# First loads reordered with waits of their own, the second weights loaded in the first stage, and the bf16 identity made at the MLP stage

**Trace summary.** How to read it: one execution, slowest core, us unless ns; L and a number is a source line. 1 busy time by engine, 2 the same in 40 slices (tenths; PEclk the granted TensorE clock), 3 DMA queues, 4 the chain that set the end, 5 groups by cost and what they waited for, 6 DMA issues and landing times. The chain is left out here.

```text
span 768.5 us, 13871 instructions
## 1 busy us (share of the span) xinstructions
PE 666.2 (87%) x4502; PEld 576.2 (75%) x4502; DVE 504.5 (66%) x1225; ACT 398.8 (52%) x1084; POOL 215.1 (28%) x394
## 2 busy tenths in 40 slices
PE   0898839988888889789999999999999999999554
PEld 0666638977777778669999889889888998998432
DVE  6499626656877777513334634367587768989996
ACT  2355216646776767633334332362576267557644
POOL 0278734434455444124432001000100011110111
PEclk9999969998999999999999999999999999999965
DMA  8000051230001000012000000000000000000001
GB/s 311 0 1 1 1 173 33 38 93 14 15 15 21 13 10 9 1 31 87 1 1 2 0 1 1 1 1 0 2 1 1 1 1 22 1 1 2 21 0 42
DMA packets 29879, 18.65 MB, mean 24 GB/s; under 512 B 23424, under 2 KB 27776, under 8 KB 29440
## 3 DMA queue, kind: packets, MB, share of 16 engines
q1 hardware_dynamic: 29824, 17.95, 8.1%
HBM read 16.37 MB, written 1.57 MB: 23 GB/s over the span
## 5 line engine op out<-in xcount | busy, mean ns | idle before, releaser
L527 PE MATMUL PS<-WD,G 128*128 128x192 f32 x960 | 164.4, 327 | 0.0
L527 PE MATMUL PS<-X,WU 128*128 128x512 f32 (+1 forms) x720 | 155.6, 368 | 4.2 <-DMA wg<-in_wg 2.9
L527 PEld LDWEIGHTS PS<-WD,G 128*128 128x128 f32 x960 | 155.8, 190 | 1.0
L1064 ACT ACTIVATE G<-PS,cols 128x512 f32<-128x512 f32 (+1 forms) x144 | 88.1, 616 | 124.2 <-PE PS L527 122.6
L527 PEld LDWEIGHTS PS<-X,WU 128*128 128x128 f32 x720 | 121.3, 190 | 28.7 <-ACT G L1064 3.6
L1035 ACT ACTIVATE E<-PS,nmC 128x128 f32<-128x128 f32 x192 | 66.9, 382 | 1.2 <-DVE nmC L1443 1.1
L1919 POOL TENSOR_TENSOR WU<-raw,WU 128x240 f32 (+1 forms) x32 | 37.0, 1157 | 86.8 <-ACT WU L943 86.8
L527 PE MATMUL PS<-cv,wpw 128*128 128x256 f32 x128 | 31.9, 406 | 20.7 <-POOL cv L1955 20.7
L1244 DVE SCALAR_TENSOR_TENSOR cv<-x,cols,cv 128x512 f32<-128x512 f32 x80 | 45.6, 642 | 4.8 <-ACT cv L953 4.8
L1244 DVE SCALAR_TENSOR_TENSOR H<-PS,comb,H 128x192 f32<-128x192 f32 x64 | 24.0, 410 | 37.6 <-PE PS L527 37.5
L527 PEld LDWEIGHTS PS<-cv,wpw 128*128 128x128 f32 x128 | 26.3, 206 | 26.5 <-issue 21.0
(11 more groups left out here) (259 smaller groups left out, 1388.6 us busy)
## 6 DMA issues: line engine op xcount, KB each, us to landing
raw<-in_w_ffn SPq DMA_DIRECT2D x32, 120.0 KB, 2.6
WD<-in_w_ffn SPq DMA_DIRECT2D x1, 2880.0 KB, 10.1
x<-in_x0b SPq DMA_DIRECT2D x1, 1572.0 KB, 8.2
rows<-in_rows SPq DMA_DIRECT2D x1, 1314.0 KB, 10.5
out<-H SPq DMA_DIRECT2D x3, 384.0 KB, 2.6
MIX<-in_w_in SPq DMA_DIRECT2D x1, 1024.0 KB, 5.0
x<-in_x1b SPq DMA_DIRECT2D x1, 786.0 KB, 10.1
x<-in_x0a SPq DMA_DIRECT2D x1, 524.0 KB, 3.3
```

The costliest lines, as they stand in the source:

```text
L527: return nc.tensor.matmul(o, l, r, start=start, stop=stop, **kw)
L1064: act.activation(q["G"][:, m, 0:size * T], up_bank(m)[:, 0:size * T], ACT.Gelu, bias=cols[:, HB + w * HCH + m:HB + w * HCH + m + 1]).then_ ...
```

**Timings so far.**

| what | value |
|---|---|
| time, median of 3 | 770.75 us (768.85 to 771.33) |
| the profiled execution's own time | 771.03 us |
| its span | 768.5 us |
| TensorE busy | 666.2 us (87%) |
| VectorE busy | 504.5 us (66%) |
| ScalarE busy | 398.8 us (52%) |
| GpSimd busy | 215.1 us (28%) |
| mean granted TensorE clock | 0.953 |

**Computes.**

```python
# 1. token layer
h = depthwise_conv7(x) + b_dw                # along the 256 rows
h = relu(w_pw @ h + b_pw); h = maxpool2(h)   # 256 -> 128 rows
y = real(fft2(h)); h = layernorm(y) * gamma + beta
# 2. attention, one head
h = h + attn(layernorm(h), Wq, Wk, Wv)
# 3. attention of 12 heads, MLP, 4 experts (top 2)
x = layernorm(h)
x = x + mha(ln1(x)); x = x + gelu(x @ mlp_w1) @ mlp_w2
h = h + x + moe(ln2(x))                      # exp_w1, exp_w2
# 4. WKV mixing; 5. a gated layer with quantised weights (bf16 here)
h = h + wkv_layer(layernorm(h)); h = h + bitlinear_ffn(layernorm(h))
```

**Patch.** Five things change. The three loads of `wpw` are issued ahead of the larger part of the input and have a semaphore of their own, `in_pw`, which TensorE waits for before its first matmul. `fd` and `fs` have the semaphore `in_dft`, waited for before the first Fourier transform. `rows` and `ident` alone remain on `in_A`, waited for by TensorE before its first transpose and by GpSimd before it first uses `gamma`. The load of `WD2` (2,880 KB) is issued behind the first stage's loads instead of behind the end of that stage. GpSimd makes `identb` at the start of the MLP stage instead of before everything else, and TensorE waits for it at its first use.

```diff
@@ -461,14 +461,14 @@
             load(A["x0"][:, 0:2], "x0a", "in_x0")
             load(A["x1"][:, 0:2], "x1a", "in_x0")
             load(cols[:, :], "cols", "in_x0")
+            sp.dma_start(A["wpw"][:, 0, 0:C], d["wpw"][:, 0, :]).then_inc(s["in_pw"], 16)
+            for p in range(2):
+                r = slice(64 * p, 64 * p + 64)
+                sp.dma_start(A["wpw"][r, 1 + p, 0:C], d["wpw"][r, 1, :]).then_inc(s["in_pw"], 16)
             load(A["x0"][:, 2:8], "x0b", "in_x")
             load(A["x1"][:, 2:8], "x1b", "in_x")
-            sp.dma_start(A["wpw"][:, 0, 0:C], d["wpw"][:, 0, :]).then_inc(s["in_A"], 16)
-            for p in range(2):
-                r = slice(64 * p, 64 * p + 64)
-                sp.dma_start(A["wpw"][r, 1 + p, 0:C], d["wpw"][r, 1, :]).then_inc(s["in_A"], 16)
-            load(A["fd"][:, :, :], "fd", "in_A")
-            load(A["fs"][:, :, :], "fs", "in_A")
+            load(A["fd"][:, :, :], "fd", "in_dft")
+            load(A["fs"][:, :, :], "fs", "in_dft")
             load(rows[:, :], "rows", "in_A")
             load(ident[:, :], "ident", "in_A")
 
@@ -477,14 +477,15 @@
                 sp.dma_start(Bm["wqk"][:, :, 128 * j:128 * j + 128], d[n][:, :, 0:128]).then_inc(s["in_B"], 16)
                 sp.dma_start(Bm["wqk"][:, :, 256 + 64 * j:320 + 64 * j], d[n][:, :, 128:C]).then_inc(s["in_B"], 16)
 
+            w_ffn = d["w_ffn"].rearrange("p (f n) -> p f n", f=NF)
+            sp.dma_start(WD2[:, :, :], w_ffn[:, :, 2 * HID:WEACH]).then_inc(s["in_D"], 16)
+
             def ended(k):
 
                 for n in ("pe", "act", "dve", "pool"):
                     sp.wait_ge(s["phase_" + n], k)
 
             ended(1)
-            w_ffn = d["w_ffn"].rearrange("p (f n) -> p f n", f=NF)
-            sp.dma_start(WD2[:, :, :], w_ffn[:, :, 2 * HID:WEACH]).then_inc(s["in_D"], 16)
 
             def load_piece(u):
 
@@ -543,6 +544,8 @@
                     last.then_inc(s["pointwise"], 1)
 
             def a_dft_c(u):
+                if u.lo == 0:
+                    pe.wait_ge(s["in_dft"], 16 * 2)
                 for p in range(2):
                     h = a["hT"][2 * u.slot + p]
                     after(pe, "relu", u, per=2, k=p + 1)
@@ -559,7 +562,7 @@
                     mm(PS[:, 6 + p, 0:C], a["fs"][:, 1, :], a["Z"][p][:, C:2 * C], False, True)\
                         .then_inc(s["dft_t"], 1)
 
-            pe.wait_ge(s["in_A"], 16 * 7)
+            pe.wait_ge(s["in_pw"], 16 * 3)
             pe.wait_ge(s["padded"], 9)
             pipelined(pe, B // 2, 2, 2, [(a_dft_c, 3), (a_pointwise, 2), (a_dft_t, 3)])
             m_ = Bm
@@ -568,6 +571,7 @@
                 after(pe, "b_normed", u)
                 if u.lo == 0:
                     pe.wait_ge(s["pooled"], B)
+                    pe.wait_ge(s["in_A"], 16 * 2)
                 after(pe, "b_zT", u, back=1)
                 pe.transpose(PS[:, 0, 0:128], m_["zn"][u.slot][:, 0:128], ident[:, :])
                 pe.transpose(PS[:, 0, 128:256], m_["zn"][u.slot][:, 128:256], ident[:, :]).then_inc(s["b_turned"], 1)
@@ -860,6 +864,7 @@
             def f_turn(b):
                 if b == 0:
                     pe.wait_ge(s["f_weights"], 2)
+                    pe.wait_ge(s["identb"], 1)
                     pe.wait_ge(s["padded"], 20)
                 issued["turn"] = b + 1
                 tb = f_bank(b, "turn").bitcast(BF16)
@@ -1911,8 +1916,6 @@
             pool.memset(magic[:, 1:2], MAGIC).then_inc(s["pool_const"], 1)
             pool.memset(minus1[:, :], -1.0).then_inc(s["pool_const"], 1)
             pool.wait_ge(s["pool_const"], 4)
-            pool.wait_ge(s["in_A"], 16 * 7)
-            pool.tensor_copy(identb[:, :], ident[:, :])
 
             def w_low(u):
                 after(pool, "w_hi", u)
@@ -1929,6 +1932,8 @@
                         .then_inc(s["a_rstd"], 1)
 
             def a_affine(u):
+                if u.lo == 0:
+                    pool.wait_ge(s["in_A"], 16 * 2)
                 for p in range(2):
                     i = 2 * u.slot + p
                     h = H[:, u.v + p * (B // 2), :]
@@ -2014,6 +2019,7 @@
             phase_end(pool, "pool", 3)
             q = D
 
+            pool.tensor_copy(identb[:, :], ident[:, :]).then_inc(s["identb"], 1)
             add_bias(0)
             copy_x(1)
             for n in "kvro":
```

**Effect.** New time over old: 0.9833, so faster.

| kernel | us, median | range | executions |
|---|---|---|---|
| before | 771.04 | 768.85 to 774.55 | 4 |
| after | 756.44 | 756.23 to 761.25 | 4 |

The ratio is 0.9833, with a 95% interval of 0.9801 to 0.9864, so the kernel after is 1.4 to 2.0% faster. The profiled execution after took 756.31 us with a span of 754.2 us, against 771.03 us with a span of 768.5 us before; the mean granted TensorE clock is 0.963 against 0.953.

The account below looks back on a forecast made before the run. The prediction took two starts, in the first and second stages, to be bounded by loads: 770.75 - 6.0 - 5.8 = 758.95, about 759.0 us, range 755.5 to 763.5.

Parts of the forecast that it names:

- the first start: First stage: GpSimd's adds start at 12.0 us, TensorE at 14.6 to 15 instead of 20.75; about 6.0 us gained.
- the second stage: Its start: without 2,880 KB ahead of the first small weights, queries are taken 6.2 to 6.6 us earlier; 5.8 us counted.
- the large load: The 2,880 KB load of second weights moves to about 12 to 24 us, when no engine waits for it.
- work that would compete: Second stage: a normalisation and two transposes done in the hole now compete, so 5.8 us counted of 6.2 to 6.6.
- The inputs were there in time: Rival, first stage: the large load holds up inputs, and a lower later clock eats the rest; 775 us, slower 0.02.
- The bf16 copy: The identity copy, moved to the later stage, costs GpSimd 0.29 us there, off the path.

**Why the prediction was right in its time and wrong in its terms.**

The time of 759.0 us lay 2.6 us above the measured median of 756.44 us, inside the range of 755.5 to 763.5. Over all three measurements of the changed kernel, its 11 times lie in two groups, four at 756.2 to 756.7 us and seven at 761.2 to 763.4 us, and the forecast stands between them. Of its two terms one was too large (6.0 us for the first start, of which 4.3 were there when the second stage began) and one too small (5.8 us for the second stage, which gave 8.0). That the sum came so close is in part luck: the two errors nearly cancel, and three of the four executions behind 756.44 us belong to the faster group, while a second measurement of the same kernel had a median of 762.31 us.

**The main cause is the second stage, and the step that named it was right.** The prediction said that ScalarE sits behind a small piece of weights that is queued behind 2,880 KB, and that the queries of the stage wait behind that piece in ScalarE's order. ScalarE's wait for the piece fell from 10.21 to 2.14 us. The second stage, from its first operation to the next stage's weights, fell from 58.3 to 50.3 us in the changed kernel; with the large load moved alone it was 50.3 us too and the kernel took 763.6 us against 770.5; with the load left where it was and all else changed, the stage stayed at 58.5 us and the kernel took 768.5 us.

**The size of that term was too small: 5.8 us was said, 8.0 us were measured.** The queries came 6.6 us earlier in the stage, as forecast, but the 0.8 us taken off for work that would compete were not lost, and 1.4 us more came behind it. With the hole (TensorE's wait of 7.5 us for the keys and queries), the first maximum of the scores came at 13.4 us of the stage and the second 4.5 us later; without it they came at 6.3 us and 3.4 us later, which is the stage's steady pace (109.22 and 113.75 us in the kernel with the start alone changed, whose stage starts at 95.8 us; 106.23 and 109.62 us in the kernel with the load alone moved, whose stage starts at 99.9 us). The likely cause of these 1.4 us is TensorE's clock behind the hole, by the traces alone, as no run set it apart. In the kernel before, the granted clock was 0.50 (1.2 GHz) when TensorE began again at 112.3 us; the four matmuls of the first scores took 1.22 us and the 12 of the next unit 2.45 us. Without the hole the clock was 1.00 at the same place (101.3 us in the changed kernel), and they took 0.71 and 1.50 us. That is 1.5 us together, an estimate of what the lower clock cost.

**The step that failed is the first start.** The prediction let GpSimd's adds run beside VectorE's taps for at most 0.9 us more than alone, put TensorE's first matmul at 14.6 to 15 us and took 6.0 us for it. The add did start early, at 11.88 us, but lasted 6.63 us where it had lasted 1.26 us, and ended 1.1 us behind VectorE's last tap of the second unit. The first matmul came at 19.34 us, 1.4 us earlier. The cause was shown by making VectorE wait until the add was done: the add then took 1.34 us and the first matmul came at 13.80 us, with the same loads in flight. The Trainium skill has this contention in "SBUF — State Buffer", section "Who interferes with whom": a VectorE instruction with both inputs in SBUF contends with a GpSimd instruction that reads SBUF, because the second input comes through the read interface they share. The traces agree that the two contend, 6.63 us against 1.34, and here the add was held up by all ten of VectorE's operations still to come.

**The start still gave 4.3 us by the end of the first stage, 2.9 of them by a way that was not forecast.** TensorE's first 16 matmuls took 5.28 us instead of 6.55, and the first Fourier transform 2.82 us instead of 4.54. Of the first 1.3 us the cause isn't shown: the last eight of the 16 took 1.89 us after, about the pace of the later units (3.62 us for 16), and the last seven took 2.59 us before, while the rows give a granted clock of 1.00 for both. For the transform the rows do show it. In the kernel before, TensorE stood idle from 27.3 to 29.35 us, and the granted clock was 0.50 (1.2 GHz) from about 30.0 to 33.4 us, in the midst of the transform; after, TensorE was idle just as long, from 24.6 to 26.75 us, and the clock was 1.00 (2.4 GHz) throughout 26.7 to 33.4 us. This repeated: in all four traces with a first matmul at 19.1 to 19.4 us, 76.5 to 76.7 us pass from it to the second stage, and in the three with it at 20.6 to 20.8 or 13.8 us, 79.2 to 79.4 us. The work is the same in all seven and only its start differs; with the start at 13.80 us the transform took 4.51 us again, with a granted clock of 0.62 over it, and 2.7 of the 5.5 us that this start was earlier were gone by the second stage. Which start gets which clock can't be told from these runs.

**What of the 4.3 us reaches the end is less sure.** With the start changed alone, the median of ten executions was 768.52 us against 770.47, so 2.0 us, and by the interval 2.6 at most. Its one trace had the 4.3 us at the second stage's start and kept 3.6 of them. Where the others lost the rest wasn't traced; the third stage, below, is where such amounts come and go. The two parts made alone, 2.0 and 6.9 us by their medians, add up to 8.9 us, close to the 8.6 us of the second measurement of the whole change.

**The third stage's 2.3 us are not shown to be the change's.** That stage contains nothing that was touched, and TensorE does the same 1,602 matmuls in it each time. It lasted 172.4 us before, and 170.1, 176.9 and 170.2 us in three traces of the changed kernel. Its length goes with the clock: the mean granted clock of the stage was 0.97 in the two short ones, 0.95 before and 0.93 in the long one, and TensorE's busy time in it was 142.7 and 143.0, 145.7 and 148.8 us. The traces of 756.31 and 763.43 us differ by 6.6 us in their spans and by 6.8 us in this stage, which fits the two groups of times, though only one execution of the slower group was traced. Adding the stretches that the code moved, 1.4, 2.9 and 8.0, gives 12.3 us between traces; the two measurements of the ratio, 0.9833 and 0.9888, make it 12.9 and 8.6 us, and the traces point to this stage for the difference.

Why a stage of untouched work gets the one clock or the other stays open, and so does whether the change has a part in it. A mean clock of 0.963 or more over the whole kernel was seen in 4 of the 11 executions of the changed kernel, in 1 of 5 with the large load alone moved (757.5 us, its lowest), and in 1 of 4 of the changed kernel with VectorE held back (750.9 us, its lowest). It was seen in none of 25 executions of the kernel before and in none of 10 with all but the large load changed; these had 0.948 to 0.955. So all six had the large load in the first stage, 6 of 20 such executions against 0 of 35 others. The earlier load may make the higher clock more frequent; no run shows how. "TensorE: Matmul & The Clock Gate" of the Trainium skill, section "Part 1: The HAM clock gate", says that the array is clocked at 1.2 GHz when it has been idle and that the number of matmuls at the lower clock differs from run to run of one kernel; both levels show here, and one kernel had 0.77 and 1.00 in the same 15 us of the third stage. An idle stretch alone did not decide it in the first stage: behind 2.0 us without work the clock fell to 0.50 in the kernel before, and behind 2.1 us it stayed at 1.00 in the changed one.

**The rest went as said.** The large load, now issued at 12.77 us, took 15.3 us instead of 10.1 and nobody waited for it. The inputs were there in time. The bf16 copy costs GpSimd 0.30 us at 316 us, and the stretch behind the third stage stayed at 438.0 against 437.7 us.

**What to carry to other kernels.**

Look at what is queued in front of the first small load that an engine waits for at the start of a stage: here a bulk load of 2,880 KB, issued at 100 us and first used at 342 us, cost that stage 8.0 us by its place alone, and the kernel 6.9 us by the medians. Before an earlier start is counted in full on GpSimd, see what VectorE does in those microseconds: an add beside VectorE's two-input operations took 6.63 us instead of 1.3, and holding VectorE back for 2 us brought the first matmul 5.5 us forward. What the whole kernel gained by that wait isn't settled: with it the median was 757.2 us, against 756.4 and 762.3 us in two measurements without it. When a gain is of the size of a stage's swing in TensorE's clock, cut the span at marks of the program and compare stretch by stretch, in more than one trace.

**What the runs showed of the hardware that was not expected.**

GpSimd's add did not lose to one VectorE operation but to ten in a row: it ended only 1.1 us behind the last of them, and took 6.63 us in all four traces in which both ran, while VectorE's operations took no longer than without it (10.67 us for twenty). A small GpSimd operation (128x1) that started amid the same kind of VectorE operations, at 35.05 us of the changed kernel, did get through: it took 0.75 us, against 0.22 us in the second stage. One unchanged kernel took 756.2 to 756.7 us in four of its executions and 761.2 to 763.4 us in seven, and three traces of it, one of the slower kind, are alike to 0.3 us outside one stage, where the granted clock differed (0.93 against 0.97) and TensorE was busy for 148.8 us instead of 142.7 with the same 1,602 matmuls.
